# New instruction orders for a gated block-sparse linear layer with LoRA mixture, on one core

## The chip, the core and the metric

The kernel runs on one core of one Trainium2 chip. The metric is the device time of one execution in microseconds, the median of several runs. The core has a matrix engine (TensorE, PE in the rows; PEld is its weight load), VectorE (DVE), ScalarE (ACT), GpSimd (POOL), and a sync engine (SP) whose queue issues all DMAs here.

## The reference, cut to what matters

```python
xn = layernorm(x)                                  # x: 2048 rows of 1024, float32
s = xn @ (weight * blocks_on(mask)).T + bias       # mask in blocks of 32 x 32; a block is on if its sum is > 0
base = xn @ W_org.T
q = mean_over_rows(xn) @ Wq.T                      # one per batch; 2 batches of 1024 rows
coeffs = softmax(q @ lora_keys.T / sqrt(128))      # 8 experts
delta = sum_e coeffs[e] * (xn @ lora_down[e]) @ lora_up[e]
out = x + s * silu(base + delta)
```

## The kernel before, in words

The rows are cut into 16 tiles of 128. Two row tiles make a group u, so 8 groups; groups 0 to 7 multiply with the masked weight (s), and "groups" 8 to 15 are the same rows again, multiplied with W_org plus the low-rank update of their batch. Matrices are held as a high and a low part in fp32r, and a product is three matmuls (lines 1011 to 1013) per 128 rows of the inner dimension, twelve per product. From group 3 on a 2 x 2 block product is done with seven products instead of eight (Strassen in Winograd's form), so sums of operand blocks have to be made: `S u.j` of the rows (into s_raw), `T s.c.j` of the weights (T1 to T4, into b_raw or temp).

Each engine runs a list of steps written out by hand as text in `ORDER` (line 108 on): one string each for SP, PE, ACT, DVE and POOL. A step waits on semaphores for what it needs; the engine goes through its list in order, so a step that waits holds all behind it. A step of one kind may stand in DVE's list or POOL's; the counters are made from the lists.

The steps that matter here, with their lines:

- SP: `LX t` loads row tile t (512 KB, L886), `LM q` mask quarter q (1 MB, L894), `LW q.i` weights of quarter q (512 KB for q 0 and 1, 1 MB for 2 and 3, L899), `LI`, `LK`, `LY` bias, query weights and keys, `RS` stores normalised rows, `LT`/`LG` load transposed or stored rows, `ST` stores blocks, `LD`, `LE`, `LU` load what the low-rank stages need. `LX6` waits for the transposes of tile 4 (L881 to L883).
- DVE: `SN t` row statistics (four instructions, L1326 to L1330), `CA` one half of a mask quarter's sums (L1340), `CB` block flags (L1347), `CM` flags of all rows out of PSUM (L1355), `W q.pc` a weight piece times its flags (L1360), `V`, `VB` the low part of a row or weight operand (L1394), `R t` row-tile sums for the mean (L1374), `N t` normalises a transposed tile (L1369, L1370), `QC n` takes a finished block out of PSUM (L1467 or L1477), `T` (L1380), `S` (L1385), `LN t.half` normalises half a tile (L1335).
- POOL: `SR t` the reciprocal root (L1546), `LN` (L1552), `XR t` the same for tiles 6 to 15, two instructions (L1558, L1560), `W` (L1566), `S` (L1571), `T` (L1591).
- ACT: `CA` (L1198), `TC` rows out of PSUM (L1164), `H`, `HB` the high part of a row or weight operand (L1221, L1235), `X t` row statistics for tiles 6 to 15 (L1172 to L1175), `BA`, `BC` spread a row's statistics (L1183, L1192).
- PE: 29 idle transposes first (L1030), `TX t.half` transposes (L1048), `CP q` spreads the block flags (L1040), `K` (L1064), `BP t` transposes the statistics (L1057), `P n` product n (115 of them), `E` products of the low-rank stages. P0 to P3 are plain float32 products straight from the masked weights (L1110).

P0 needs TC0.0 and the weight pieces W0.0 to W0.3, these need CM0, this CP0, this CB0, and this both halves of mask quarter 0. P1 needs TC1.0, and so on. P11 takes the PSUM bank that QC3 empties. The first T sums work on four pieces of 512 columns at once, so on 2048 columns:

```python
def t_operands(s, c, j):
    cs = slice(0, 4) if s == 0 else slice(c, c + 1)
    tmp, r = temp[:, cs, :], b_raw
```

T0.0.3 comes first, then T0.0.1, then T0.0.2, then T0.0.4, each waiting for the one ahead (`t_waits`).

Of the kernel before, what the change touches and what calls it, by code (L numbers as in the profile page):

```python
# [97 lines left out]
def order_of(text):  # L98
# [16 lines left out]
    LD0.0.1 LD0.1.2 LE0.0.1 LE0.1.1 LE0.1.0 LD0.0.2 RS14 LE0.0.3 LD0.3.0 LE0.1.3 ST58 LD0.1.3 LD0.2.0 ST56 LE0.0.2
    LE0.1.2 LE0.2.0 LD0.2.1 LE0.3.0 LD0.3.1 LD0.3.2 ST55 LD0.2.3 ST57 LG9.0 LE0.2.1 LD0.2.2 LB0 LB2 LE0.3.3 LE0.3.1
    LE0.2.3 LE0.2.2 RS15 LB3 LD0.3.3 LG10.0 LE0.3.2 LG9.1 LR0 LR1 LR2 LG10.1 LB1 LR3 LG11.0 LB4 ST60 LR5 ST64 LR4
    LG11.1 ST66 LB6 ST67 ST65 LB7 LR6 LB8 LB5 LB10 LB9 ST70 LR8 LR9 LR7 ST72 LG12.0 LB12 LR10 LG12.1 ST73 LU1.1.0
    LR11 LB11 LU1.1.1 ST77 LU1.7.0 ST74 LU1.7.1 LR13 LB14 LD1.0.0 LU1.3.0 LB13 LU1.3.1 ST80 ST79 LR12 LR14 LU1.2.0
    LB15 LU1.2.1 LD1.0.1 LD1.1.0 LE1.0.0 LD1.1.2 LD1.1.1 LR15 LE1.1.0 LD1.1.3 LD1.0.3 LD1.0.2 LE1.0.1 LD1.3.0  # L120
    LE1.1.1 LE1.0.3 LD1.2.0 LE1.1.3 LE1.0.2 ST83 ST84 LG13.0 LE1.1.2 LD1.2.2 LE1.3.0 LE1.2.0 LD1.3.1 LD1.2.1 LE1.3.1
    LE1.2.1 LD1.3.3 LB19 LD1.3.2 LE1.2.3 LE1.3.3 LB16 ST85 LE1.2.2 LD1.2.3 LB17 LE1.3.2 LR16 LG13.1 ST86 LG14.0 LR19
    LB18 LR18 LG14.1 LG15.0 LR20 ST88 LR17 ST92 LB20 ST93 LG15.1 LB22 ST94 LB21 LR22 LR23 LR21 LB23 ST95 ST100 LR24
    ST101 LB27 LB25 LB24 ST98 ST102 LB26 LR28 LR25 LR27 LB28 LR29 LR26 LB30 ST105 LR31 LB29 LR30 ST107 ST108 LB31
# [7 lines left out]
    E0.1.4 E0.0.3 E0.1.3 E0.2.1 E0.3.1 E0.2.2 E0.3.2 E0.2.6 E0.3.6 E0.2.5 E0.3.5 E0.2.7 E0.3.7 E0.2.4 E0.3.4 E0.2.3
    E0.3.3 P59 P60 P61 P62 P63 P64 P65 P66 P67 P68 P69 P70 P71 P72 P73 P74 P75 P76 P77 P78 P79 P80 P81 P82 P83 P84
    P85 P86 E1.0.1 E1.1.1 E1.0.2 E1.1.2 E1.0.6 E1.1.6 E1.0.5 E1.1.5 E1.0.7 E1.1.7 E1.0.4 E1.1.4 E1.0.3 E1.1.3 E1.2.1
    E1.3.1 E1.2.2 E1.3.2 E1.2.6 E1.3.6 E1.2.5 E1.3.5 E1.2.7 E1.3.7 E1.2.4 E1.3.4 E1.2.3 E1.3.3 P87 P88 P89 P90 P91
    P92 P93 P94 P95 P96 P97 P98 P99 P100 P101 P102 P103 P104 P105 P106 P107 P108 P109 P110 P111 P112 P113 P114
# [7 lines left out]
    PB6.1 D2 H39 GE0 QS42 H35 QO44 BC15 QS43 H44 H42 H37 QS47 H38 H45 D3 H41 H43 H40 QS49 QO51 QS50 H48 H47 QS53 H46
    US0.7.1 US0.1.0 US0.7.0 US0.1.1 U0.1.1 US0.3.1 QS55 U0.1.0 U0.3.1 US0.3.0 U0.3.0 US0.2.0 U0.5.0 U0.2.0 US0.2.1
    U0.2.1 QO57 U0.6.1 U0.5.1 ES0.0.0 U0.6.0 ES0.1.0 H55 U0.7.1 U0.7.0 HB1.0.0 ES0.0.1 U0.4.0 ES0.1.1 U0.4.1 ES0.0.3
    GE1 ES0.1.3 HB1.0.1 HB1.1.0 HB1.2.1 HB1.2.0 ES0.2.0 HB1.1.1 HB1.3.0 ES0.3.0 HB1.3.1 ES0.2.1 HB1.4.1 HB1.0.3 H53
    HB1.4.0 ES0.3.1 HB1.0.2 ES0.2.3 H54 ES0.3.3 HB1.5.0 H50 HB1.5.1 HB1.1.2 HB1.2.2 HB1.2.3 HB1.6.0 HB1.1.3 H49
    HB1.3.3 HB1.3.2 HB1.6.1 QS59 HB1.4.2 HB1.5.2 H51 HB1.5.3 HB1.4.3 H52 HB1.6.3 HB1.6.2 QS62 H59 QS64 H60 H57 QF60
    QS63 H58 H56 QF64 QO66 QS68 H61 H62 H63 QF65 QS70 H64 H66 QF67 QS71 H68 H67 H65 H70 QF70 QO72 QF73 H69 H73 H71  # L150
    QS75 H72 QF74 H74 QS77 QF77 H75 QO79 H76 QS78 US1.1.1 QF80 US1.1.0 U1.1.1 U1.1.0 US1.7.0 US1.7.1 QS81 US1.3.0
    QS83 US1.3.1 QF83 U1.5.0 U1.3.1 U1.5.1 U1.6.1 QF84 US1.2.0 US1.2.1 QO85 U1.2.1 U1.2.0 U1.6.0 U1.4.0 U1.4.1
    U1.3.0 ES1.0.0 QF86 U1.7.0 ES1.1.0 U1.7.1 ES1.0.1 HB2.0.0 ES1.1.1 ES1.0.3 ES1.1.3 HB2.2.0 HB2.1.0 HB2.2.1
# [1486 lines left out]
```

## Time and profile before

| what | value |
|---|---|
| median of 3 runs | 433.43 us (433.14 to 433.71) |
| the profiled execution's span, first to last instruction | 427.9 us |
| median less that span, what lies around it | 5.5 us |
| mean granted TensorE clock | 0.991 |
| PE / DVE / ACT / POOL busy | 414.2 / 382.6 / 240.8 / 52.7 us |

The profile comes from one execution; no total time of its own stands beside its span, so the difference above is taken to the median of the runs. A clock of 1.00 is TensorE's 2.4 GHz level, 0.50 its 1.2 GHz level. A PE that is called busy may be running at the lower one, and its busy time counts plain transposes as well as products.

### The profile page before, as it was taken

What the parts mean: (1) busy time and instruction counts of PE and PEld (TensorE: products, weight loads), DVE (VectorE), ACT (ScalarE), POOL (GpSimd) and SP (SyncE); (2) the same over time, 40 slices, a digit from 0 to 9 for tenths busy, and PEclk for the clock granted to TensorE, in tenths of its full rate; (3) what the DMA queues carried; (4) which work ended last, traced back from release to release, by engine and by line L of the source; (5) the groups of instructions that cost most, each with busy time, mean ns of one, the idle gap of its engine ahead of it and who ended that gap; (6) DMA issues with size and microseconds to landing.
All of it is one profiled execution on the core that took longest, in us unless ns stands there. A gap on an engine that the chain in (4) does not pass through costs nothing.

```text
span 427.9 us, 6112 instructions
## 1 busy us (share of the span) xinstructions
PE 414.2 (97%) x1857; PEld 336.1 (79%) x1857; DVE 382.6 (89%) x592; ACT 240.8 (56%) x427; POOL 52.7 (12%) x61
## 2 busy tenths in 40 slices
...
GB/s 299 408 409 185 125 146 303 312 225 288 221 306 313 300 289 163 364 379 303 295 382 268 61 123 196 170 369 360 295 368 371 352 100 124 94 227 236 189 249 162
DMA packets 45280, 110.51 MB, mean 258 GB/s; under 512 B 4928, under 2 KB 6208, under 8 KB 44480
## 3 DMA queue, kind: packets, MB, share of 16 engines
...
## 4 chain that ended last, share of the span: by engine, by line
PE 36%; DMA 6%; DVE 6%; issue 4%; ACT 2%; SPq 1%; DVEq 0%; ACTq 0%
PE psA L1011 12%; PE psA L1012 12%; PE psA L1013 12%; DMA b_hi<-d_dram 2%; DMA d_snaps<-d_dram 1%; DMA b_raw<-in_up_dram 1%; DMA s_in<-s_dram 1%; DMA xres<-in_x_nat_dram 1%; DVE cst L1509 1%; DVE a_lo L1394 1%; DVE b_lo L1394 1%; DVE b_raw L1404 1%; SPq L974 0%; DVE cst L1477 0%; ACT cst L1295 0%
## 5 line engine op out<-in xcount | busy, mean ns | idle before, releaser
L1011 PE MATMUL psA<-b_hi,a_hi 128*128 128x512 f32 (+1 forms) x444 | 173.4, 391 | 0.6 <-ACT snaps L1279 0.6
L1013 PE MATMUL psA<-b_hi,a_lo 128*128 128x512 f32 (+1 forms) x444 | 172.1, 388 | 0.0
L1012 PE MATMUL psA<-b_lo,a_hi 128*128 128x512 f32 (+1 forms) x444 | 172.0, 387 | 0.0
L1011 PEld LDWEIGHTS psA<-b_hi,a_hi 128*128 128x128 f32 x444 | 83.4, 188 | 18.4 <-ACT snaps L1279 1.3
L1013 PEld LDWEIGHTS psA<-b_hi,a_lo 128*128 128x128 f32 x444 | 83.4, 188 | 17.3
L1012 PEld LDWEIGHTS psA<-b_lo,a_hi 128*128 128x128 f32 x444 | 83.4, 188 | 16.4
L1394 DVE TENSOR_TENSOR b_lo<-b_raw,b_hi 128x512 fp32r<-128x512 f32 (+2 forms) x78 | 59.6, 790 | 0.2 <-ACT b_hi L1235 0.2
L1235 ACT ACTIVATE b_hi<-b_raw 128x512 fp32r<-128x512 f32 (+2 forms) x66 | 44.7, 716 | 20.4 <-DVE b_raw L1401 5.1
L1279 ACT ACTIVATE snaps<-psA 128x512 f32<-128x512 f32 x39 | 23.1, 591 | 39.6 <-PE psA L1013 39.6
L1221 ACT ACTIVATE a_hi<-s_raw 128x512 fp32r<-128x512 f32 x52 | 31.7, 623 | 15.3 <-DVE s_raw L1385 13.6
L1394 DVE TENSOR_TENSOR a_lo<-s_raw,a_hi 128x512 fp32r<-128x512 f32 x52 | 35.1, 689 | 1.0 <-ACT a_hi L1221 0.8
L1221 ACT ACTIVATE a_hi<-xq 128x512 fp32r<-128x512 f32 x43 | 26.2, 622 | 13.4 <-PE psA L1013 8.2
L1394 DVE TENSOR_TENSOR a_lo<-xq,a_hi 128x512 fp32r<-128x512 f32 x43 | 29.2, 686 | 2.5 <-ACT a_hi L1221 2.5
L1509 DVE TENSOR_TENSOR cst<-cst,s_in 128x512 f32<-128x512 f32 x31 | 21.3, 688 | 9.0 <-DMA s_in<-s_dram 4.9
L1477 DVE TENSOR_TENSOR cst<-psA,snaps 128x512 f32<-128x512 f32 x37 | 25.2, 686 | 2.0 <-issue 1.3
L1011 PE MATMUL psA<-b_hi 128*128 128x512 f32 x64 | 25.0, 390 | 0.9 <-DMA b_hi<-d_dram 0.9
L1012 PE MATMUL psA<-b_lo,b_hi 128*128 128x512 f32 x64 | 24.9, 389 | 0.0
L1013 PE MATMUL psA<-b_hi 128*128 128x512 f32 x64 | 24.9, 389 | 0.0
L1515 DVE TENSOR_TENSOR cst<-cst,xres 128x512 f32<-128x512 f32 x30 | 20.5, 688 | 4.7 <-DMA xres<-in_x_nat_dram 4.0
L1295 ACT ACTIVATE cst<-cst 128x512 f32<-128x512 f32 x23 | 14.4, 626 | 13.6 <-DVE cst L1477 12.6
L1374 DVE TENSOR_REDUCE xpart<-xq 128x8 f32<-128x1024 f32 x16 | 19.2, 1212 | 0.0
L1110 PE MATMUL psA<-b_raw,xq 128*128 128x512 f32 x32 | 17.3, 696 | 1.6 <-POOL b_raw L1566 1.6
...
## 6 DMA issues: line engine op xcount, KB each, us to landing
b_hi<-d_dram SPq DMA_DIRECT2D x24, 512.0 KB, 5.8
xn_dram<-xq SPq DMA_DIRECT2D x16, 512.0 KB, 5.4
...
xq<-xn_dram SPq DMA_DIRECT2D x16, 512.0 KB, 5.2
...
```

Source lines behind the costliest of these rows:

```text
L1011: nc.tensor.matmul(ps, l_hi, r_hi, start=first, stop=False, skip_group_check=True)
L1012: nc.tensor.matmul(ps, l_hi, r_lo, start=False, stop=False, skip_group_check=True)
L1013: return nc.tensor.matmul(ps, l_lo, r_hi, start=False, stop=over, skip_group_check=True)
L1110: ins = nc.tensor.matmul(bank, a_quarter(0, i[0], i[2])[:, c * P:(c + 1) * P], w_raw(W_OPS.index(op))[:, c, :], start=c == 0 and first, st ...
L1221: nc.scalar.activation(a_hi[:, m % ARING, :], a_source(m), ACT.Copy).then_inc(act_hi, 1)
L1235: nc.scalar.activation(b_hi[:, hi_of.get(op, op), b_piece(s, op, pc), :], b_source(s, op, pc), ACT.Copy)\
L1279: nc.scalar.activation(snap(n), bank_of(n), ACT.Copy).then_inc(act_post, 1)
L1374: nc.vector.tensor_reduce(xpart[:, t, :], x_tile(t // 2, t % 2).rearrange("p (k r) -> p k r", r=P), AX.X, ALU.add).then_inc(dve_R, 1)
L1394: nc.vector.tensor_tensor(lo, raw, hi.bitcast(F32), ALU.subtract).then_inc(dve_lo, 1)
L1477: nc.vector.tensor_tensor(cst_of(n), bank, snap(copied), ALU.add).then_inc(dve_post, 1)
L1509: nc.vector.tensor_tensor(cst_of(n), cst_of(n), s_in[:, j % 4, :], ALU.mult).then_inc(dve_post, 1)
L1515: nc.vector.tensor_tensor(cst_of(n), cst_of(n), xres[:, j % 4, :], ALU.add).then_inc(dve_res, 1)
```

## The change

All five lists are set anew; nothing else is touched. PE's products keep their order, P0 to P114 and the E steps; what changes among them is where transposes, CP, K, BP and G stand. SP, PE and ACT have the same steps as before. 18 steps move from DVE to POOL: LN0.0, 1.1, 2.0, 2.1, 3.0, 3.1, 4.0, 4.1, W0.3, W2.0, T0.0.1, T0.0.2, S3.3, S4.2, S13.4, S14.1, S14.4, S15.3. Six move from POOL to DVE: W0.0, LN1.0, W3.0, S3.4, DT0.2, S15.1. Below, the head of each list; the rest is set anew in the same manner.

```diff
 SP
-    LX0 LX2 LM0 LX1 LX3 LW0.0 LW0.1 LM1 LX4 LW1.1 LW1.0 LM2 LM3 LI LW2.0 LK LY LX5 RS2 LW3.0 ST2 RS0 LX6 LX8 RS1 RS4
+    LX2 LX0 LM0 LW0.0 LX1 LW0.1 LM1 LX3 LW1.0 LW1.1 LM2 LW2.0 LI LX4 LM3 LK LW3.0 LX5 LY RS1 RS0 LX6 LX8 RS2 ST2
...
 PE
-    TX0.0 TX0.1 CP0 P0 TX1.0 TX1.1 CP1 TX2.0 TX2.1 P1 P2 CP2 TX3.0 P3 TX3.1 K P4 CP3 TX4.0 P5 TX4.1 P6 P7 P8 P9 P10
-    P11 TX5.0 TX5.1 P12 BP6 P13 P14 P15 P16 BP7 BP8 P17 P18 BP9 P19 P20 P21 P22 P23 BP10 BP11 P24 P25 P26 P27 BP12
+    TX0.0 CP0 TX0.1 P0 TX1.0 TX1.1 TX2.0 CP1 P1 TX2.1 P2 P3 CP2 TX3.0 P4 TX3.1 P5 P6 K CP3 P7 TX4.0 TX4.1 P8 P9
+    P10 P11 TX5.0 TX5.1 P12 P13 P14 P15 P16 BP6 BP7 P17 P18 P19 P20 BP8 P21 P22 BP9 P23 P24 BP10 BP11 P25 P26
...
 ACT
-    TC0.0 CA0.0 TC0.1 H4 H6 HB0.0.2 CA1.1 CA1.0 TC1.0 H2 H0 TC1.1 HB0.0.0 HB0.0.3 HB0.1.0 CA2.1 CA2.0 TC2.0 TC2.1
-    HB0.1.1 HB0.0.1 H1 TC3.0 H3 CA3.0 TC3.1 H5 HB0.7.0 H8 HB0.2.0 H7 X6 TC4.0 H10 TC4.1 H9 H11 BA6 TC5.0 X8 HB0.4.0
+    CA0.0 TC0.0 TC0.1 CA1.0 CA1.1 TC1.0 H0 TC2.0 HB0.0.3 H6 HB0.0.1 TC1.1 H2 HB0.1.0 CA2.1 HB0.0.0 CA2.0 HB0.0.2
+    TC2.1 HB0.1.1 H4 H1 H5 CA3.0 H7 TC3.0 H3 HB0.7.0 TC3.1 HB0.2.0 H8 X6 TC4.0 H10 TC4.1 BA6 X8 H11 TC5.1 X7 H9
+    HB0.6.0 HB0.4.0 TC5.0 BA7 BC6 BC7 X9 BA8 X10 BA9 X11 H12 BC8 H13 H15 HB0.5.0 HB0.3.0 BA10 PB3.0 BC9 BA11 H14
...
 DVE
-    SN0 SN2 LN0.0 CA0.1 SN1 CB0 CM0 SN3 W0.1 W0.2 W0.3 LN1.1 LN2.0 LN2.1 V4 CB1 CM1 SN4 V2 V0 R1 W1.1 LN3.0 LN3.1
-    CB2 VB0.0.2 LN4.1 VB0.0.0 VB0.0.3 CA3.1 LN4.0 CM2 V1 VB0.0.1 W2.0 QC3 V3 CB3 KD VB0.1.1 QC2 VB0.1.0 CM3 SN5 R2
-    R0 VB0.7.0 V5 V6 VB0.2.0 QC6 QC7 R3 T0.0.3 V8 LN5.0 V10 V7 T0.0.1 V9 T0.0.2 T0.0.4 QC12 VB0.4.0 QC14 V11 R4
-    VB0.6.0 N6 QC13 R5 N7 R6 S3.2 N8 S3.3 QC15 R7 QC18 QC19 V12 N9 VB0.3.0 V13 V14 QC22 V15 QC23 BD V16 DT0.1 R8
-    PB3.1 GA0 DT0.4 S4.1 VB0.5.0 V17 V19 V18 S4.3 V20 S4.2 DT0.3 N10 S4.4 QC28 N11 VD0 V21 QC31 V23 V22 V26 N12 V25
+    SN0 SN2 CA0.1 CB0 CM0 W0.0 W0.1 W0.2 SN1 LN1.0 CB1 CM1 V0 SN3 W1.1 VB0.0.1 V2 VB0.0.3 R1 VB0.1.0 VB0.0.0 CB2
+    VB0.0.2 VB0.1.1 QC2 CM2 V1 CA3.1 SN4 CB3 V3 V6 R0 V4 VB0.7.0 V5 KD CM3 W3.0 SN5 VB0.2.0 V8 T0.0.3 QC3 QC7
+    LN5.0 V10 R4 V7 R3 R2 QC6 V11 T0.0.4 QC12 QC13 V9 VB0.6.0 VB0.4.0 N7 N6 QC15 QC18 R6 S3.2 QC14 R5 N8 QC19
+    V12 S3.4 V15 V13 N9 VB0.3.0 V14 S4.1 QC22 QC23 BD V16 PB3.1 R8 V17 DT0.1 VB0.5.0 DT0.2 V19 DT0.3 V20 S4.4
...
 POOL
-    SR0 LN0.1 SR2 SR1 W0.0 LN1.0 W1.0 SR4 SR3 W3.0 XR6 SR5 LN5.1 XR8 XR7 XR9 S3.1 XR11 XR10 S3.4 XR12 DT0.2 XR13
-    XR14 S5.4 XR15 S7.2 EG0.1.3 T1.0.1 T1.0.4 EG0.3.3 T1.2.1 S9.2 S11.3 EG1.1.3 T2.0.1 T2.1.2 T2.2.3 S15.1 QR102
+    SR0 LN0.0 SR2 LN0.1 LN2.0 LN2.1 W0.3 SR1 LN1.1 W1.0 SR3 LN3.1 LN3.0 W2.0 SR4 LN4.0 LN4.1 SR5 XR6 LN5.1
+    T0.0.1 T0.0.2 XR7 XR8 XR9 S3.1 S3.3 XR10 XR11 S4.2 XR12 XR13 XR14 XR15 S5.4 S7.2 EG0.1.3 T1.0.1 T1.0.4
+    EG0.3.3 T1.2.1 S9.2 S11.3 EG1.1.3 T2.0.1 T2.1.2 T2.2.3 S13.4 S14.1 S14.4 S15.3 QR102
```

## Rows read from the trace of the kernel before

**Rows 1.** Busy time by stretch: length, each engine (instructions), granted clock, DMA share, GB/s.

```profile
13.60:20.50 6.90, 6.05 (x7) 2.46 (x8) 5.27 (x13) 2.82 (x5) 1.46 (x2) 0.51 1.02 411
...
63.60:103.40 39.80, 39.80 (x182) 32.97 (x181) 39.08 (x43) 34.86 (x64) 11.13 (x17) 1.00 0.82 291
```

**Rows 2.** Timeline of PE: a product from 48.11 us, and BP7, BP8 behind P16.

```profile
48.11 0.39 PE L1011 MATMUL psA<-b_hi,a_hi 128*128 128x512 f32 x1
...
50.83 0.39 PE L1011 MATMUL psA<-b_hi,a_hi 128*128 128x512 f32 x1
...
73.74 0.60 PE L1057 MATMUL psM<-ident,bcst 128*128 128x128 f32 x4
```

**Rows 3.** Who PE waited for (us, times, longest): late waits, first and last.

```profile
PE psA L1011 <- DMA b_hi<-d_dram: 0.9, 1, 0.9
...
PE psA L1011 <- DMA d_snaps<-d_dram: 0.2, 1, 0.2
```

**Rows 4.** Timeline of PE, 0 to 26 us: start, duration, instructions, [idle before].

```profile
12.61 0.24 PE L1040 MATMUL psM<-bmx,sel 128*128 128x16 bf16 x4 [3.48 <-DVE bmx L1347]
14.45 6.66 PE L1110 MATMUL psA<-b_raw,xq 128*128 128x512 f32 x8 [1.59 <-POOL b_raw L1566]
...
22.88 3.60 PE L1110 MATMUL psA<-b_raw,xq 128*128 128x512 f32 x8
```

**Rows 5.** Timeline of DVE, 0 to 26 us: CA0.1, CB0, CM0.

```profile
9.32 1.22 DVE L1340 TENSOR_REDUCE cnt<-masks 128x1 f32<-128x1024 int32 x1 [1.34 <-DMA masks<-in_mask_dram]
...
12.30 0.17 DVE L1347 SCALAR_TENSOR_TENSOR bmx<-cnt,diag 128x16 bf16<-128x16 f32 x1
12.89 0.23 DVE L1355 COPY bmask<-psM 128x64 f32<-128x64 f32 x1 [0.43 <-PE psM L1040]
```

**Rows 6.** Timeline of POOL, 0 to 26 us: W0.0.

```profile
13.25 1.05 POOL L1566 TENSOR_TENSOR b_raw<-b_raw,bmask 128x512 f32<-128x512 f32 x1 [0.24 <-DVE bmask L1355]
```

**Rows 7.** DMA issues LW0.0 (3.12), LM1 (4.09), LX6 (42.88): KB, us to landing.

```profile
b_raw<-in_weight_dram SPq DMA_DIRECT2D x1, 512.0 KB, 10.0
...
masks<-in_mask_dram SPq DMA_DIRECT2D x1, 1024.0 KB, 12.8
...
x_nat_sb<-in_x_nat_dram SPq DMA_DIRECT2D x1, 512.0 KB, 3.3
```

**Rows 8.** Timeline of ACT: the first of quarter 1's two mask sums.

```profile
16.89 1.06 ACT L1198 ACTIVATE masks<-masks 128x1024 f32<-128x1024 int32 x1
```

**Rows 9.** Timeline of DVE: V9, T0.0.4, VB0.5.0.

```profile
60.57 0.69 DVE L1394 TENSOR_TENSOR a_lo<-psM,a_hi 128x512 fp32r<-128x512 f32 x1
...
63.64 2.29 DVE L1380 TENSOR_TENSOR b_raw<-b_raw 128x2048 f32<-128x2048 f32 x1 [0.19 <-issue]
...
101.10 2.29 DVE L1394 TENSOR_TENSOR b_lo<-b_raw,b_hi 128x2048 fp32r<-128x2048 f32 x1
```

**Rows 10.** Timeline of POOL: S sums beside DVE's row sums, one SBUF step, several.

```profile
86.21 1.29 POOL L1571 TENSOR_TENSOR s_raw<-xq,s_raw 128x512 f32<-128x512 f32 x1
...
124.43 1.62 POOL L1571 TENSOR_TENSOR s_raw<-xq,s_raw 128x512 f32<-128x512 f32 x1 [10.70 <-DVE s_raw L1385]
...
384.31 1.87 POOL L1571 TENSOR_TENSOR s_raw<-xq 128x512 f32<-128x512 f32 x1 [36.02 <-DMA xq<-xn_dram]
```

**Rows 11.** Timelines of ACT (X6, HB0.6.0, TC) and POOL (XR6's two steps, LN5.1).

```profile
46.81 1.04 ACT L1172 ACTIVATE x_nat_sb<-x_nat_sb 128x1024 f32<-128x1024 f32 x1
...
68.69 1.90 ACT L1235 ACTIVATE b_hi<-b_raw 128x2048 fp32r<-128x2048 f32 x1
70.76 0.59 ACT L1164 ACTIVATE xq<-psM 128x512 f32<-128x512 f32 x1
...
49.55 0.75 POOL L1558 TENSOR_SCALAR var<-ssq 128x1 f32<-128x1 f32 x1 [5.11 <-ACT x_nat_sb L1175]
50.38 0.55 POOL L1560 TENSOR_TENSOR stat<-var,neg_half 128x1 f32<-128x1 f32 x1
...
51.55 0.77 POOL L1552 TENSOR_SCALAR x_nat_sb<-x_nat_sb,stat 128x512 f32<-128x512 f32 x1
```

More of the change, by code:

```diff
@@ L115 @@
[L115 to L124, printed above, removed]
@@ L132 @@
[L132 to L136, printed above, removed]
@@ L144 @@
[L144 to L153, printed above, removed]
@@ new lines @@
+    LU0.1.0 LG8.0 LU0.1.1 LU0.7.0 LU0.7.1 LE0.1.0 LE0.0.0 LU0.3.0 LD0.0.0 LU0.3.1 ST46 ST52 ST49 LU0.2.0 LD0.1.0
+    LU0.2.1 ST51 LD0.0.2 LD0.0.1 LD0.1.1 ST56 LD0.0.3 LE0.0.1 LD0.1.2 LE0.1.1 LD0.2.0 LE0.1.3 LE0.0.3 LD0.3.1
+    LD0.1.3 LE0.0.2 LE0.1.2 LD0.3.0 LE0.2.0 LD0.2.2 LD0.2.1 LE0.3.1 LE0.2.1 LE0.3.0 ST55 ST57 LD0.3.2 LD0.3.3
+    LD0.2.3 LE0.2.3 LE0.3.3 LE0.2.2 LE0.3.2 LG10.0 LG9.0 LR0 ST58 RS15 LG9.1 LR1 LR2 LB0 LG10.1 LB1 LB5 LB2 LR3
+    LB3 ST60 LB4 LG11.0 ST65 LR5 ST64 LG11.1 LR4 LB6 ST66 LG12.0 ST67 LR6 LR8 LB8 LB7 LB9 ST72 LR7 LG12.1 LR9
@@ new lines @@
+    LB10 ST70 LB11 LR10 LB12 LU1.1.0 ST73 LU1.1.1 ST74 LB13 ST77 LU1.7.0 LR12 LR11 LU1.7.1 LB14 LD1.0.0 LU1.3.0
+    LU1.3.1 LD1.1.0 ST79 LR13 LR15 LR14 LU1.2.0 LU1.2.1 ST80 LB15 LD1.1.1 LE1.0.0 LD1.0.1 LE1.1.0 LE1.0.1
+    LD1.0.3 LD1.0.2 LD1.3.0 LD1.1.2 LE1.0.3 LE1.1.1 LE1.0.2 LE1.1.3 LD1.1.3 LD1.3.1 LD1.2.0 LE1.1.2 LE1.2.1
+    LE1.2.0 ST86 LE1.3.0 LD1.2.1 LG14.0 LD1.2.2 LG13.0 LE1.3.1 LD1.3.3 LE1.2.3 LD1.3.2 LB19 LE1.3.3 LD1.2.3
+    LE1.2.2 ST84 LE1.3.2 LR17 LB17 LR18 LR19 ST85 LR16 LG13.1 ST83 LB18 LG14.1 LG15.0 LB16 LG15.1 LB22 LB20 LB21
@@ new lines @@
+    LB23 ST92 ST88 LR21 ST93 LR20 ST94 ST95 LR23 LR22 ST98 LB26 LR24 LB24 LR27 ST100 ST101 LR25 LB28 ST102 LB30
+    LB25 LB27 LR26 LR29 LB31 ST105 LB29 LR28 LR31 ST107 LR30 ST108 ST111 ST112 ST113 TS0 TS1
+    """,
+    """
+    TX0.0 CP0 TX0.1 P0 TX1.0 TX1.1 TX2.0 CP1 P1 TX2.1 P2 P3 CP2 TX3.0 P4 TX3.1 P5 P6 K CP3 P7 TX4.0 TX4.1 P8 P9
+    P10 P11 TX5.0 TX5.1 P12 P13 P14 P15 P16 BP6 BP7 P17 P18 P19 P20 BP8 P21 P22 BP9 P23 P24 BP10 BP11 P25 P26
+    P27 BP12 BP13 P28 P29 P30 P31 P32 P33 P34 BP14 P35 P36 P37 P38 BP15 G0 P39 P40 P41 P42 P43 P44 P45 P46 P47
```

93 lines of the change are left out of this document (54 added, 39 removed).

## The prediction, made before the changed kernel was seen

> **What bounds the kernel now.** I read busy time by stretch first, then PE's waits, then the first 25 us engine by engine, and last the places where the new order makes VectorE (DVE) wait for GpSimd (POOL). In the steady part PE is busy all the time at a granted clock of 1.00 [rows 1]; a product's twelve matmuls take 2.72 us, 48.11 to 50.83 [rows 2], and no order makes that shorter. What is left to win lies early, or in waits. The late waits are five, from 0.9 down to 0.2 us, in all 2.2 us [rows 3]. The start is dearer: PE waits 3.48 us for the mask's block flags and 1.59 for the first masked weights, and P0, the first real product, then takes 6.66 us where P1, the same work, takes 3.60 (eight matmuls, a start every 0.43) [rows 4]. P0 lies in 13.6 to 20.5 us, where the granted clock was 0.51, the 1.2 GHz level; P1 ran at 2.4 GHz [rows 1, 4]. After P1 starts, the list has no PE wait before the low-rank stage [rows 3]. So what P1 gains reaches the end if everything that feeds PE comes as much earlier. DVE is the engine that may not: 39.08 of 39.8 us busy in 63.6 to 103.4 [rows 1].
>
> **The start, step by step.** In the old order DVE does SN1 between CA0.1, which ends at 10.54, and CB0 at 12.30: 1.7 us in the way. CP0 follows at 12.61, CM0 at 12.89 [rows 4, 5], POOL's W0.0 from 13.25 takes 1.05 [rows 6], P0 starts 0.15 later. The weights are no earlier: W00, issued at 3.12, lands 10.0 us later, at 13.1 [rows 7]. Both chains are cut. M0 lands at 9.3, where DVE's wait for it ends [rows 5], and stays third in the queue. From W00 (13.1) to M1 (issued at 4.09, 12.8 us later: 16.9) three half megabytes land [rows 7], 1.27 us each. W00 now lands next behind M0, at 10.6, W01 at 13.1 instead of 14.4, M1 at 15.6. X0 and X2 swap, which makes SN0 one tile (1.27) later; DVE's idle 1.34 us ahead of CA0.1 [rows 5] hides that, and without it the mask's chain would pay it in full.
>
> New chain: CA0.1 ends at 10.54, CB0 at once, CP0 0.3 later at 10.9, CM0 ends at 11.4, W0.0, now DVE's, takes 0.69 like any two-input step of 512 columns [rows 9], P0 at 12.2 instead of 14.45. TC0.0 stands behind one mask sum on ACT and is ready by 11.1. P0's third quarter wants W0.2 at 13.9, DVE has it then (W01 at 13.1); POOL's W0.3 is due at 14.8 and ends at 14.3. I allow 0.1.
>
> P0's clock: in the old run PE did 0.24 us of CP0 between TX0 and 14.45, and the clock fell near 13.6 [rows 1, 4]. In the new one CP0 and TX0.1 come at 10.9 to 11.6 and P0 from 12.2, so I take it to hold 2.4 GHz, and P0 ends at 15.7. Now SN1 is late: behind W0.2, 13.9 to 15.6; then SR1 0.55 and LN1.1 0.77 on POOL, as the same operations take in [rows 11]; TX1 at 17.0, TX2.0 until 18.1. CP1 stands ahead of P1: M1 at 15.6, ACT's two sums from there, 1.15 each with their short second part [rows 8], CB1, CP1 at 18.35, TC1.0 until 18.5, P1 at 18.65. The old P1 started at 22.88 with TX2.1 (0.43) done, which now follows it. Gain: 22.88 - 18.65 - 0.43 - 0.1 = 3.7 us.
>
> To P16 that lead meets one near deadline: QC3, which empties P11's PSUM bank, now stands behind W3.0, VB0.2.0 and T0.0.3 on DVE; counting the single steps I find it ready about 1 us ahead of P11, an estimate. Bias, keys and X4 go back in the queue by several us, but their users (QC2, K, SN4) stand behind DVE's and PE's backlog; that costs nothing while the backlog lasts, and at most the 1.27 us of a tile without it.
>
> **GpSimd's part.** 18 steps leave DVE for POOL, 6 come back. Three of 2048 columns go (2.28 each [rows 9]) and one comes; of the small ones ten more go than come, at 0.5 to 0.7. DVE is relieved of about 10 us, some 8 of them before 100 us. That removes no PE wait by itself; it pays for PE's lead. Most of POOL's new steps have long cover, T0.0.1 and T0.0.2 have not. T0.0.4 stays on DVE and needs T0.0.2; behind it in DVE's order stand QC12, QC13, V9 and VB0.6.0; on ACT HB0.6.0 waits for T0.0.4, and HB0.4.0, TC5.0 and BA7 stand behind that; and PE's BP7, right behind P16, waits for BA7.
>
> Price of a POOL sum of 512 columns: 1.29 us beside DVE's row sums and PSUM steps, 1.62 with one two-input SBUF step beside it, 1.87 at the dearest [rows 10]. No row shows 2048 columns. Below, four weight pieces, 4 x 1.05 = 4.2 [rows 6]; above, 4 x 1.87 = 7.5. I take 4 x 1.29 = 5.2, and 0.3 once for V7, the one SBUF step of that kind that DVE's new order has there among QC, R and V steps fed from PSUM.
>
> Start of T0.0.1: LX6 waits for TX4.1, which moves behind P7. Four products, K and transposes after the new P4 that is 44.1 (LX6 issued at 44.4, in the old run at 42.88). X6 lands 3.3 us later [rows 7], its statistics take 2.7 on ACT (46.81 to 49.55), XR6 1.4, LN5.1 0.8 [rows 11]: 52.7. T0.0.2 ends at 52.7 + 10.4 + 0.3 = 63.4. DVE waits for it with nothing else to do by some 5 us. Then T0.0.4 2.3 [rows 9], HB0.6.0 and HB0.4.0 1.9 each, TC5.0 and BA7 about 0.5 each [rows 11]: BP7 at 70.5. PE wants it at 70.1 (the old one at 73.74 [rows 2], less 3.7): 0.4 lost. Next in line is VB0.5.0 for P28: from T0.0.4 at 63.64 to its end at 103.39 [rows 9] took 39.8 us and now has about 3 us less ahead of it, so 100.2; P28, twelve products on, wants it near 101.
>
> The Trainium skill (GPSIMD Engine Reference, 4.1 Engine selection) puts elementwise work on a tile on VectorE, since two-input steps are about twice as slow on GpSimd. The rows agree, 1.29 to 0.69 [rows 9, 10]; by that rule the moves lose wherever GpSimd sets the end, which is rival three.
>
> **Sum.** 3.7 - 0.4 = 3.3 us. The late 2.2 us I leave as they are; new orders there may take away all of it or add as much. The span of 427.9 becomes 424.6; the median lies 5.5 above the profiled span (433.43), so 430.1.
>
> **Rivals.** One: the clock falls before P0. PE works less between 8 and 10 us than it did, as TX0.1 has moved behind CP0, and nothing excludes an earlier fall. Then P0 takes 6.5 from 12.2, TX1 and TX2.0 follow from 18.7, in part at half speed, P1 starts near 21.0: gain 1.45, so 432.0. The Trainium skill (TensorE: Matmul & The Clock Gate, Part 1: The HAM clock gate) has the monitor's window run freely, not from the kernel's start; the one trace here cannot show that, and by that rule this case could come and go between executions.
>
> Two: POOL's sums at the middle row, 1.62 x 4 = 6.5 each. T0.0.2 ends at 65.7, BP7 is 2.7 late, gain 1.0: 432.4. For it speaks that any shift puts other DVE steps beside them; against it, that DVE stands idle while POOL is late and so stops disturbing it.
>
> Three, the other side: the same place at the dearest row, 7.5 each. T0.0.2 ends at 67.7, BP7 is 4.7 late, 1.0 slower than now: 434.4. It is slower from the point where T0.0.2 ends after 66.7, and every us from there costs one.
>
> Four: the lead is real and a later wait takes it back, since DVE has 0.7 us to spare in forty [rows 1] and PE's demands on it all come earlier: 433.4. Against it stand the 8 us that DVE gives to POOL.
>
> **Chances.** Forecast 0.52 (its own range 428.5 to 431.2: the sums at 4.2 to 5.8, late waits by a us or so); clock 0.18; middle row 0.12; dearest row 0.11; taken back 0.07. Leaving out the dearest row's worse half and the far ends of the others, the range is 428.2 to 433.8. 0.2% of the time, 0.87 us, is about what a measurement can tell from no change. Faster: 0.51 of the forecast, 0.16 of the clock, 0.08 of the middle row: 0.75. Slower 0.12 (the dearest row, a little of the last). Same 0.13.
>
> **What would show it.** Right: P0 at about 12.2 with a start every 0.43, P1 near 18.7, POOL's two sums of 2048 columns at 5 us each with the second ending near 63, a DVE pause of some 5 us ahead of T0.0.4, no PE wait over 0.5 us between P1 and 150 us. Wrong: a start every 0.86 in P0; M0 landing later than 9.3 with the weights right behind it; sums of 6 us and more with a PE wait at L1057; QC3 late for P11; new waits over 1 us around the two low-rank stages (190 to 230 and 305 to 345 us).

## The result, and the profile after

| what | before | after |
|---|---|---|
| median | 433.28 us (4 runs, 430.26 to 433.71) | 425.69 us (4 runs, 424.75 to 427.35) |
| ratio of the times | | 0.9873, 95% interval 0.9834 to 0.9913 |
| span of the profiled execution | 427.9 us | 423.6 us, its own time 425.27 |
| PE / DVE / ACT / POOL busy | 414.2 / 382.6 / 240.8 / 52.7 us | 413.8 / 379.4 / 239.9 / 74.3 us |

The time lies below the forecast of 430.1 us and below its range. The profiled span fell by 4.3 us where 3.3 were forecast, and the medians by 7.6: the two do not tell the same, and that is the first thing the experiments had to settle.

The changed file has four lines more ahead of the code, so L1110 of before is L1114 here. Who PE waited for after (us in total, times, longest), beside [rows 3]:

```profile
PE psA L1052 <- POOL x_nat_sb L1556: 1.6, 1, 1.6
PE psA L1034 <- POOL ident L1532: 1.6, 1, 1.6
PE psM L1044 <- DVE bmx L1351: 1.0, 1, 1.0
PE psA L1015 <- DVE a_lo L1398: 1.0, 2, 0.8
PE psA L1114 <- DVE b_raw L1364: 0.2, 1, 0.2
```

The late waits of before that [rows 3] leave out are these three:

```profile
PE psA L1011 <- ACT snaps L1279: 0.6, 1, 0.6
PE psM L1071 <- DVE kqs L1436: 0.3, 1, 0.3
PE psA L1011 <- DVE a_lo L1394: 0.2, 1, 0.2
```

All five, 2.2 us, are gone; two others for a_lo, 1.0 us in all, have come. At the start, the wait for the block flags (L1044) fell from 3.48 us to 1.0 and that for the weights (L1114) from 1.59 to 0.2 [rows 4]. The first 23 us of PE after:

```profile
10.66 0.26 PE L1044 MATMUL psM<-bmx,sel 128*128 128x16 bf16 x4 [1.03 <-DVE bmx L1351]
10.77 1.09 PE L1052 MATMUL psA<-ident,x_nat_sb 128*128 128x128 f32 x4
12.05 6.04 PE L1114 MATMUL psA<-b_raw,xq 128*128 128x512 f32 x8 [0.18 <-DVE b_raw L1364]
17.92 1.04 PE L1052 MATMUL psA<-ident,x_nat_sb 128*128 128x128 f32 x8
...
19.33 3.68 PE L1114 MATMUL psA<-b_raw,xq 128*128 128x512 f32 x8
```

P0 starts at 12.05 instead of 14.45, P1 at 19.33 instead of 22.88; TX2.1 (0.43), done ahead of the old P1, follows the new one. The gain at P1 is 22.88 - 19.33 - 0.43 = 3.1 us. P0 still takes 6.04 us. Busy time by stretch after, columns as in [rows 1] (the last but two is the granted clock):

```profile
6.80:13.60 6.80, 3.98 (x20) 2.42 (x19) 5.59 (x15) 2.34 (x4) 5.75 (x7) 0.73 0.99 358
13.60:20.50 6.90, 6.90 (x26) 3.73 (x25) 3.10 (x10) 3.38 (x6) 3.26 (x4) 0.77 1.03 423
63.60:103.40 39.80, 39.75 (x183) 32.62 (x182) 37.51 (x40) 35.75 (x65) 11.64 (x17) 1.00 0.84 284
```

The clock at its 1.2 GHz level has moved forward in part, from 13.6 to 20.5 us (0.51 in before) into the stretch ahead of it, and still lies under P0. DVE has 2.3 us to spare in the forty from 63.6 where it had 0.7. DVE at the start (CA0.1, W0.2, SN1, LN1.0, CB1), and at T0.0.4 and VB0.5.0:

```profile
9.00 1.21 DVE L1344 TENSOR_REDUCE cnt<-masks 128x1 f32<-128x1024 int32 x1
...
13.00 0.69 DVE L1364 TENSOR_TENSOR b_raw<-b_raw,bmask 128x512 f32<-128x512 f32 x1 [0.50 <-DMA b_raw<-in_weight_dram]
13.61 1.28 DVE L1330 BATCH_NORM_STATS2 nat_stats<-x_nat_sb 128x6 f32<-128x512 f32 x2
...
16.04 0.55 DVE L1339 TENSOR_SCALAR x_nat_sb<-x_nat_sb,stat 128x512 f32<-128x512 f32 x1 [0.66 <-POOL stat L1550]
17.73 0.18 DVE L1351 SCALAR_TENSOR_TENSOR bmx<-cnt,diag 128x16 bf16<-128x16 f32 x1 [1.14 <-ACT masks L1202]
...
62.70 2.29 DVE L1384 TENSOR_TENSOR b_raw<-b_raw 128x2048 f32<-128x2048 f32 x1 [1.22 <-PE psA L1017]
...
99.97 2.28 DVE L1398 TENSOR_TENSOR b_lo<-b_raw,b_hi 128x2048 fp32r<-128x2048 f32 x1
```

The releaser named at 62.70 is not the one: T0.0.4 waits for T0.0.2, and that ends on POOL at 62.50. POOL's two sums of 2048 columns after:

```profile
52.69 4.78 POOL L1595 TENSOR_TENSOR temp<-temp,b_raw 128x2048 f32<-128x2048 f32 x1
57.60 4.90 POOL L1595 TENSOR_TENSOR b_raw<-b_raw 128x2048 f32<-128x2048 f32 x1
```

And PE at BP6 and BP7, where the forecast saw a wait of 0.4 us [rows 2], and at the first matmul of P28, which needs VB0.5.0; neither row names a wait:

```profile
70.32 0.60 PE L1061 MATMUL psM<-ident,bcst 128*128 128x128 f32 x4
...
102.40 0.47 PE L1015 MATMUL psA<-b_hi,a_hi 128*128 128x512 f32 x1
```

### The profile page after: what moved, and what is told of

Same layout as the page of the kernel before. It is cut to its first block, busy times and chain, and to the rows that moved or that the text cites. A ratio compares the mean times of both kernels' runs of the same rounds, so it can differ in the third digit from the quotient of the medians.

```text
span 423.6 us, 6111 instructions
## 1 busy us (share of the span) xinstructions
PE 413.8 (98%) x1857; PEld 336.3 (79%) x1857; DVE 379.4 (90%) x580; ACT 239.9 (57%) x427; POOL 74.3 (18%) x73
## 4 chain that ended last, share of the span: by engine, by line
PE 92%; DVE 3%; DMA 1%; issue 1%; ACT 0%; DVEq 0%
PE psA L1015 29%; PE psA L1017 28%; PE psA L1016 28%; PE psA L1114 4%; DMA a_raw<-in_up_dram 1%; PE psM L1052 1%; PE psM L1061 1%; PE psM L1068 0%; DVE cst L1519 0%; DVE cst L1513 0%; DVE temp L1418 0%; DVE cnt L1344 0%; PE psA L1052 0%; DVE cst L1499 0%; ACT a_raw L1246 0%
## 5 line engine op out<-in xcount | busy, mean ns | idle before, releaser
L1398 DVE TENSOR_TENSOR b_lo<-b_raw,b_hi 128x512 fp32r<-128x512 f32 (+2 forms) x78 | 58.7, 783 | 1.3 <-ACT b_hi L1239 1.1
L1398 DVE TENSOR_TENSOR a_lo<-s_raw,a_hi 128x512 fp32r<-128x512 f32 x52 | 36.9, 722 | 0.6 <-ACT a_hi L1225 0.4
L1398 DVE TENSOR_TENSOR a_lo<-xq,a_hi 128x512 fp32r<-128x512 f32 x43 | 30.2, 709 | 1.8 <-ACT a_hi L1225 1.8
L1513 DVE TENSOR_TENSOR cst<-cst,s_in 128x512 f32<-128x512 f32 x31 | 22.4, 723 | 6.7 <-DMA s_in<-s_dram 2.9
L1519 DVE TENSOR_TENSOR cst<-cst,xres 128x512 f32<-128x512 f32 x30 | 21.5, 724 | 2.6 <-DMA xres<-in_x_nat_dram 1.6
L1580 POOL TENSOR_TENSOR b_raw<-b_raw,worg_sb 128x512 f32<-128x512 f32 x3 | 4.4, 1473 | 101.3 <-DMA worg_sb<-in_w_org_dram 52.9
```

Source lines behind the costliest of these rows:

```text
L1398: nc.vector.tensor_tensor(lo, raw, hi.bitcast(F32), ALU.subtract).then_inc(dve_lo, 1)
L1513: nc.vector.tensor_tensor(cst_of(n), cst_of(n), s_in[:, j % 4, :], ALU.mult).then_inc(dve_post, 1)
L1519: nc.vector.tensor_tensor(cst_of(n), cst_of(n), xres[:, j % 4, :], ALU.add).then_inc(dve_res, 1)
```

## The experiments

### The level: what lies around a span

Both kernels were run again, unchanged.

> The kernel before, unchanged, to see the span of each of its executions. Theory A: the time of an execution lies about 1.7 us above its own span, as in the four runs of the changed kernel (425.27 us for a span of 423.6), and the profile of before, with its span of 427.9 us, was of an execution shorter than the three timed ones; then runs of about 433.4 us have spans near 431.7, runs near 430 have spans near 428, and what differs is inside the execution. Rival B: some 5.5 us lie around the span of this kernel; then runs of 433.4 us have spans of 427.9.

> The changed kernel once more, beside the kernel before on the same chip. If theory A holds for both kernels, its times again lie 1.7 us above its spans. If the gain of the median is the 4.3 us by which the profiled spans differ, the ratio lies near 0.990; if it is the 7.6 us by which the medians differed, near 0.982.

> The changed kernel again, on the same chip as the three others, to compare with: 4.5 us below the kernel before, spans 422.7 to 426.2, no PE wait over 1 us between 25 and 300 us.

Theory A holds. In each of these executions, of both kernels, the time lies 1.7 to 1.9 us above its own span: 430.04 for 428.2, 424.47 for 422.7. Twelve runs of before gave 428.69 to 432.69 us, 80 further runs of it beside the experiments 428.29 to 433.89 with a median of 430.4, and only five of these above 433. The kernel after gave 424.47 to 427.91 in 16 runs (median 426.0). Two comparisons of the kernels with more runs put the ratio at 0.9891 (0.9869 to 0.9913) and 0.9887 (0.9851 to 0.9924), which is 4.7 to 4.9 us. So executions of one kernel spread over 3 to 5 us, the three first runs of before lay at the upper end, and the profiled one (its own time must have been near 427.9 + 1.8 = 429.7) in the lower half. Two things are seen to differ between executions. The second mask quarter, for which ACT waits ahead of CA1, landed at 15.24 us in after_third and at 16.53 and 16.63 in two runs below that ask for it in the same place; that this makes part of the spread is not shown, as P1 came at 19.37, 19.33 and 19.08 there. The other is the clock: in after, after_again and after_third the 29 idle transposes, which start at 1.57 in all three, took 5.81, 5.00 and 5.92 us, the granted clock from 6.8 to 20.5 was 0.75, 0.88 and 0.75, P0 took 6.04, 5.26 and 6.22, P1 started at 19.33, 18.64 and 19.37, and the spans were 423.6, 422.7 and 423.6. So among these three some 0.7 us at P1 go with the clock. Why the first three runs were all long stays open; no trace of them exists.

### The start, one part at a time

```diff
 start_only, on the orders of before
-SP   LX0 LX2 LM0 LX1 LX3 LW0.0 LW0.1 LM1 LX4
+SP   LX0 LX2 LM0 LW0.0 LX1 LW0.1 LM1 LX3 LX4
-DVE  SN0 SN2 LN0.0 CA0.1 SN1 CB0 CM0 SN3 W0.1 W0.2 W0.3 LN1.1
+DVE  SN0 SN2 LN0.0 CA0.1 CB0 CM0 W0.0 W0.1 SN1 W0.2 W0.3 SN3 LN1.1
-POOL SR0 LN0.1 SR2 SR1 W0.0 LN1.0
+POOL SR0 LN0.1 SR2 SR1 LN1.0
```

> The orders of before with the start of the changed kernel alone: W00 ahead of X1 and X3 in the queue, CB0, CM0 and W0.0 ahead of SN1 on DVE; nothing else moves to GpSimd. Theory S: the two shortened chains are the gain; P0 starts near 12.2 us, P1 some 3 us earlier than 22.9, and about 3 us of that reach the end: span 3 us below that of before, the late waits of 2.2 us stay. Rival G: DVE cannot keep up without the steps that went to GpSimd; the lead of P1 is taken back by PE waits before 110 us, and the span falls by less than 1 us.

Theory S fell: the ratio to before was 1.0018 (0.9998 to 1.0037). P0 did come at 12.25, but P1 only at 21.95; before_again, without the edit, has it at 22.20. On DVE:

```profile
16.91 1.29 DVE L1326 BATCH_NORM_STATS2 nat_stats<-x_nat 128x6 f32<-128x512 f32 x2 [1.32 <-DMA x_nat<-in_x_nat_dram]
...
19.06 1.00 DVE L1335 TENSOR_SCALAR x_nat<-x_nat,stat 128x512 f32<-128x512 f32 x2
19.97 0.69 DVE L1394 TENSOR_TENSOR a_lo<-xq,a_hi 128x512 fp32r<-128x512 f32 x1
20.57 0.17 DVE L1347 SCALAR_TENSOR_TENSOR bmx<-cnt,diag 128x16 bf16<-128x16 f32 x1
```

SN3 stands ahead of LN1.1 and CB1 in the old list and waits for X3, which the new queue brings last; LN2 and V4 then hold CB1 until 20.57 where the changed kernel has it at 17.73. That is not rival G either, which put the loss between P1 and 110 us. The new place of X3 needs SN3 behind CB1, as the change has it, and LN2 out of the way.

```diff
 queue_old, on the changed kernel
-SP   LX2 LX0 LM0 LW0.0 LX1 LW0.1 LM1 LX3 LW1.0
+SP   LX2 LX0 LM0 LX1 LX3 LW0.0 LW0.1 LM1 LW1.0
 x0_first, on the changed kernel
-SP   LX2 LX0 LM0
+SP   LX0 LX2 LM0
```

> The changed kernel with its weights W00 and W01 behind X1 and X3 in the queue again, all else as changed. The prediction's two chains: W00 lands near 13.1 instead of 10.0 to 10.4, so P0 starts near 14 instead of 12; SN1 stands behind W0.2 on DVE, W01 lands near 14.4 instead of 13, so SN1, LN1.0 and TX1 come 1.4 us later, and P1 about 1.5 us; span 1 to 1.5 us above the changed kernel. Rival: P1 is set by the mask's second quarter, which lands as before; then P1 is late by under 0.5 us and the span within 0.5.

> The changed kernel with X0 ahead of X2 in the queue, as before. The trace of after shows M0 landing at 8.1 and CA0.1 starting at 9.0, behind SN2 and SN0. Theory: the swap is what holds the mask's chain; with X0 first CA0.1 starts near 8.3 and P0 0.5 to 0.8 us earlier, but P1 waits for SN1's chain and the second mask quarter and does not move, so the span stays within 0.3 us. Rival: P1 moves with P0, span 0.6 us less.

queue_old: P0 at 13.96, P1 at 20.92, ratio 0.9955 (0.9932 to 0.9978). The weights' place in the queue is worth 1.6 us at P1 against the 19.33 of after, and by the ratio, 0.9955 for 0.9891, some 2.7 us in the time, more than expected. PE also waited 0.72 us for VB0.5.0 at 104.68 there, with which its trace accounts for 2.3. x0_first: CA0.1 starts at 8.52 as M0 lands, P0 at 11.62, P1 at 18.88, ratio 0.9898 (0.9861 to 0.9936), the same as after. M0's chain is no longer what P1 waits for; so the swap of X0 and X2, which does delay CA0.1 to 9.00, costs nothing.

```diff
 warm_hold, on the changed kernel: idle(n) issues n of the idle transposes
-            for _ in range(WARM): nc.tensor.matmul(psA[:, ACC - 1, 0:P], ident, ident, ...)
+            idle(39)
...
+                if st == ("CP", 0): idle(8)
+                if st == ("P", 0): idle(6)
```

> The changed kernel with idle transposes on PE wherever it waited ahead of P0: ten more at the head (39 instead of 29), eight ahead of CP0, six ahead of P0. Theory C: PE's gaps let the clock fall before or in P0; without them P0 holds 2.4 GHz and takes about 3.6 us instead of 5.3 to 6.0, but P1 gains only 0 to 0.7 us of it, since SN1 and the second mask quarter end at about 18.3 either way: P1 near 18.6, span 0 to 0.7 below the changed kernel. Rival one: the half clock sets P1, which starts 1.5 us earlier or more. Rival two: the clock falls whatever PE does there; P0 stays at 5.3 to 6.0.

The clock held. The two stretches of [rows 1] at the start, and PE, in warm_hold:

```profile
6.80:13.60 6.80, 5.89 (x45) 4.76 (x44) 5.33 (x13) 2.23 (x4) 4.16 (x6) 1.00 1.02 347
13.60:20.50 6.90, 5.81 (x26) 2.88 (x25) 3.70 (x10) 3.27 (x6) 3.82 (x4) 1.00 1.02 419
```

```profile
12.66 1.96 PE L1121 MATMUL psA<-b_raw,xq 128*128 128x512 f32 x4
14.84 2.03 PE L1121 MATMUL psA<-b_raw,xq 128*128 128x512 f32 x4 [0.22 <-DVE b_raw L1371]
17.73 1.22 PE L1059 MATMUL psA<-ident,x_nat_sb 128*128 128x128 f32 x8 [0.87 <-DVE x_nat_sb L1346]
...
103.77 0.47 PE L1015 MATMUL psA<-b_hi,a_hi 128*128 128x512 f32 x1 [1.38 <-DVE b_lo L1405]
```

P0 took about 4.2 us, and PE then waited 0.87 us for LN1.0 (L1346): what sets P1 is SN1's chain. P1 was at 19.33, the very time of after, in an execution whose loads came 1.1 us later (M1 at 16.53 for 15.44), so the held clock may have made up for that. The time did not move: ratio 0.9892 (0.9854 to 0.9930). Theory C holds for the time; that the clock is worth nothing at all at P1 is not shown, and the 0.7 us between the executions of the changed kernel speak against it. What was ahead of P1 came back at 103.77, as a wait for VB0.5.0.

### GpSimd's two sums

```diff
 t_on_dve, on the changed kernel
-DVE  QC6 V11 T0.0.4 QC12
+DVE  QC6 V11 T0.0.1 T0.0.2 T0.0.4 QC12
-POOL LN5.1 T0.0.1 T0.0.2 XR7
+POOL LN5.1 XR7
```

> The changed kernel with T0.0.1 and T0.0.2 back on DVE, right ahead of T0.0.4. Theory G: without GpSimd's two sums DVE is late; T0.0.4 starts about 3.4 us later than 62.7 (two sums of 2.28 each, less the pause of 1.2), BA7 and so BP7 are late by some 2 us, and the span is 2 to 3 us longer than that of the changed kernel. Rival S: the moves to GpSimd are worth nothing by themselves; the span stays within 0.5 us.

T0.0.4 starts at 65.52 instead of 62.70, and PE waits ahead of BP7:

```profile
72.10 0.81 PE L1061 MATMUL psM<-ident,bcst 128*128 128x128 f32 x4 [1.55 <-ACT xq L1168]
```

Ratio 0.9930 (0.9903 to 0.9958) against 0.9891 for the changed kernel on the same chip, 1.7 us. The intervals still overlap (0.9903 to 0.9913), and the medians, 427.21 and 426.29, differ by 0.9. So Theory G has the place, which the trace shows; the price is less than its 2 to 3 us and not known well.

### The two halves

Each kernel below takes the head of one set of five lists, and behind it what is left of the other set in its order; all steps are there once.

```diff
 head_after:  lists of after to LY, P6, TC2.1, CB3, LN4.1 (SP, PE, ACT, DVE, POOL), then before's
 tail_after:  lists of before to LY, P6, H8, CB3, W1.0, then after's
 front_after: lists of after to LT12, P31, H14, VB0.5.0, XR11, then before's
 late_after:  lists of before to LT12, P31, H14, VB0.5.0, DT0.2, then after's
 front_fix, on front_after
-POOL XR11 XR12 DT0.2 XR13
+POOL XR11 XR12 XR13 DT0.2
 late_fix, on late_after
-DVE  V15 QC23 BD ... DT0.4 S4.1 VB0.5.0
+DVE  V15 S4.1 QC23 BD ... DT0.4 VB0.5.0
-POOL S3.4 XR12 DT0.2 S4.2
+POOL S3.4 S4.2 XR12 DT0.2
```

> The lists of the changed kernel up to about 30 us (SP to LY, PE to P6, ACT to TC2.1, DVE to CB3, POOL to LN4.1, so with LN1.1, LN2, LN3, LN4, W0.3 and W2.0 on GpSimd), and behind that the order of the kernel before, T0.0.1, T0.0.2 and the S sums on DVE. Theory H: the start needs GpSimd's normalisations too, and with them its gain at P1 (3.1 us) reaches the end: P1 starts near 19, the span is about 3 us below that of the kernel before, the late PE waits stay near 2.5 us. Rival G: DVE without relief from 45 us on takes the lead back; span within 1 us of before.

> The other half: the lists of the kernel before up to about 30 us, behind that the order of the changed kernel. Theory L: the late PE waits (2.2 to 2.5 us before, 0.2 to 1.0 us after) go by the later orders alone; P1 starts near 22.5 as before, the span is 1 to 2 us below before, and with head_after the two gains add up to the 4.3 to 5.5 us of the whole change. Rival: the late waits go by the lead of PE's start only, or DVE, relieved too late, loses elsewhere; span as before or longer.

> The lists of the changed kernel up to about 105 us (SP to LT12, PE to P31, ACT to H14, DVE to VB0.5.0, POOL to XR11, so with T0.0.1 and T0.0.2 on GpSimd), and behind that the order of the kernel before. Theory F: what head_after lost between 41 and 48 us is gone, the lead of 3.1 us at P1 holds to 105 us and reaches the end, less late waits of 2.2 to 2.5 us as before: span 2.5 to 3.5 us below the kernel before. Rival: with PE 3 us earlier the old later orders wait more, and the gain at the end is under 1.5 us.

> The other half: the lists of the kernel before up to about 105 us (POOL to DT0.2), then the orders of the changed kernel. Theory L: the late PE waits of 2.2 to 2.5 us fall to about 1 us by the later orders alone, P1 as before near 22.5: span 1.2 to 2 us below the kernel before, and the two halves add up to the 4.3 to 5.5 us of the whole. Rival: the late waits stay or grow; span as before or longer.

> front_after with one step moved: XR13 ahead of DT0.2 on GpSimd, so that the 5.0 us in which PE waited for BP13 at 101 to 106 us go, and the half clock behind them. Theory F: the lead of 3.1 us at P1 reaches 110 us; behind it the old later orders wait as before or more (2.2 to 4.0 us), so the span is 1.5 to 3 us below the kernel before, 425.5 to 427. Rival: the lead meets another wait at once, and the span stays within 1 us of before.

> late_after with S4.1 earlier on DVE (behind V15) and S4.2 ahead of XR12 and DT0.2 on GpSimd, so that the 4.1 us in which PE waited at 103 to 107 us go. Theory L: the late waits stay under 0.6 us as in late_after, against 2.2 to 2.5 us before, with PE no later than before: span 1.5 to 2.5 us below the kernel before, near 426; with front_fix this adds up to the whole. Rival: the late waits were only gone because PE was 4 to 7 us late; now they come back to 2 us, and the span is as before.

By time all six miss their theory: head_after 1.0018 (0.9988 to 1.0048), tail_after 1.0148, front_after 1.0144, late_after 1.0127, front_fix 1.0070 (1.0040 to 1.0101), late_fix 1.0097 (1.0060 to 1.0133). Each has one new wait where the lists meet; one row of PE from each:

```profile
47.73 0.47 PE L1012 MATMUL psA<-b_hi,a_hi 128*128 128x512 f32 x1 [0.88 <-DVE b_lo L1395]
```

```profile
44.97 1.11 PE L1049 MATMUL psM<-ident,x_nat_sb 128*128 128x128 f32 x4 [6.11 <-DVE kq L1423]
```

```profile
106.46 0.66 PE L1058 MATMUL psM<-ident,bcst 128*128 128x128 f32 x2 [5.05 <-ACT bcst L1184]
```

```profile
107.53 1.08 PE L1058 MATMUL psM<-ident,bcst 128*128 128x128 f32 x4 [4.10 <-ACT bcst L1184]
```

```profile
105.08 0.77 PE L1012 MATMUL psA<-b_hi,a_hi 128*128 128x512 f32 x1 [3.05 <-DVE b_lo L1395]
```

```profile
113.80 0.80 PE L1012 MATMUL psA<-b_hi,a_hi 128*128 128x512 f32 x1 [4.00 <-ACT snaps L1280]
```

They stand in the order in which the kernels are named above. In head_after P1 came at 19.12, and the lead was lost in the forties: the old DVE list has KD early, PE's new one K late, so DVE stood 3.51 us at KD with VB0.7.0 behind it. PE's waits there are only 0.27 and 0.88 us; between them its clock was at the 1.2 GHz level, behind the small matmuls of K, CP3 and a row of transposes (columns as in [rows 1]):

```profile
43.00:45.00 2.00, 2.00 (x6) 1.59 (x5) 2.00 (x4) 0.00 (x0) 2.00 (x1) 0.50 0.67 203
```

Eight matmuls from 42.59 started 0.43 us apart instead of 0.23, which is 1.6 us more; with the waits that is 2.7 of a lead of about 3. In front_fix the sum d_raw, ahead of VB0.5.0 on DVE, waited 3.01 us for a load that the queue brings late. So a mixture says little on the time of a half, and whether the two gains add up by themselves stays open. Two things can be read from the traces all the same. The lead of the start does hold as far as the new lists go: front_fix has the transposes BP12 and BP13 at 101.43, the changed kernel at 101.76. And the late waits go with the later lists. PE's waits behind 110 us, summed from the rows of its timeline that carry one, without the seam at 113.80 of late_fix:

| later lists | late waits, us |
|---|---|
| of before | before 2.2, before_again 2.5, start_only 1.2, head_after 1.7, front_after 4.0, front_fix 2.3 |
| of after | after 1.0, after_again 0.2, after_third 1.0, x0_first 0.7, t_on_dve 0.6, queue_old 0.4, warm_hold 0.4, tail_after 0.8, late_after 0.3, late_fix 0.5, start_new 1.0, start_vb 0.7 |

The two rows come close (1.2 in start_only, 1.0 in after) and do not overlap. With the later lists of after the waits are small whether PE is early or late (the first E step starts at 190.57 in after, at 198.03 in late_fix); with those of before they are there whether it starts at 194.03 (before) or at 195.99 (front_fix). So the waits go with the later lists and not with the lead of the start; which steps in the lists do it is not shown.

### A version beyond both

```diff
 start_new, on warm_hold
-SP   LX2 LX0 LM0
+SP   LX0 LX2 LM0
-DVE  CA0.1 CB0 CM0 W0.0 W0.1 W0.2 SN1 LN1.0 CB1
+DVE  CA0.1 CB0 CM0 W0.0 W0.1 SN1 W0.2 LN1.0 CA1.1 CB1
-ACT  CA0.0 TC0.0 TC0.1 CA1.0 CA1.1 TC1.0
+ACT  CA0.0 TC0.0 TC0.1 CA1.0 TC1.0
-POOL LN2.0 LN2.1 W0.3 SR1 LN1.1
+POOL LN2.0 LN2.1 SR1 W0.3 LN1.1
 start_vb, on start_new
-DVE  PB3.1 R8 V17 DT0.1 VB0.5.0 DT0.2
+DVE  PB3.1 V17 VB0.5.0 R8 DT0.1 DT0.2
```

> The idle transposes of warm_hold, X0 first in the queue as in x0_first, and P1's own chain shortened: SN1 ahead of W0.2 on DVE, SR1 ahead of W0.3 on GpSimd, and of the second mask quarter one half summed by DVE (CA1.1) instead of both on ACT. Theory: with P0 at 2.4 GHz the end of LN1 and CP1 set P1, and each comes 1 us earlier: P1 at 17.5 to 18.3 instead of 18.6 to 19.3, and the span is 0.5 to 1.5 us below the changed kernel if DVE feeds the later products as much earlier. Rival: the lead shows at P1 and is given back by a DVE wait before 110 us; span within 0.4.

> start_new with VB0.5.0 moved ahead of R8 and DT0.1 on DVE (1.6 us earlier). Theory: the 1.10 us that PE waited at 102 us in start_new were VB0.5.0, the step that the prediction named as next in line; without it the start's lead reaches the end, and the span is about 1 us below start_new and the changed kernel, 422 or less where DMA is undisturbed. Rival: another step of DVE is late there, or the later waits take it; within 0.4 us of the changed kernel.

start_new: 424.96 us, ratio 0.9880 (0.9848 to 0.9912); start_vb: 425.45 us, 0.9888 (0.9847 to 0.9928). Neither can be told from the changed kernel. P1 was at 18.74 and 19.08 in executions whose second mask quarter landed late (16.63 in start_vb). The wait for VB0.5.0 that start_new has

```profile
103.23 0.47 PE L1015 MATMUL psA<-b_hi,a_hi 128*128 128x512 f32 x1 [1.10 <-DVE b_lo L1405]
```

is gone in start_vb, with 0.38 us at a BP step in its place and 0.65 of late waits, and its span of 423.7 is that of after. The theory has the place right, and the gain at the end is not to be seen in a spread of 3 us.

## Why the prediction was wrong, point by point

**The level.** The step that failed is "the median lies 5.5 above the profiled span (433.43), so 430.1". What lies around a span is 1.8 us; the other 3.7 were the distance between the profiled execution and three long ones. With 1.8 the same sum gives 424.6 + 1.8 = 426.4, which is 0.7 above the 425.69 measured; that it comes so near is in part luck, as the terms below missed in both directions. The gain as a ratio also had to be read against 430, not 433.

**The late waits.** "The late 2.2 us I leave as they are": they fell to 1.0, which gives 1.2 us of the 4.3. The prediction named them as open and gave them no term. The runs tie the change to the new later lists.

**The start.** P0 was forecast at 12.2 and came at 12.05, W0.2 at 13.9 and came at 13.00 when W01 landed (13.1 forecast for that). The step "so I take it to hold 2.4 GHz" failed: PE waited 1.60 us ahead of TX0.0 and 1.03 ahead of CP0, the granted clock was 0.73 in 6.8 to 13.6, and P0 took 6.04 us as in rival one. It took 5.26 and 6.22 in two further executions of the same kernel. The Trainium skill (TensorE: Matmul & The Clock Gate, Part 1: The HAM clock gate) has the monitor run freely of the kernel's start; that the same kernel's P0 differs by 0.96 us between executions, and its first 29 transposes by 0.92, agrees. But rival one's price, P1 at 21.0 and 1.45 us of gain, was too high as well: P1 came at 19.33, 18.64 and 19.37. The low stretch also began sooner and was partly spent in the waits, and TX1, TX2.0 and CP1 took 1.4 us behind P0 (17.92 to 19.33) where the rival has 2.3. Forecast for P1 was 18.65. The gain there is 3.1 us for 3.7. The claim that the swap of X0 and X2 is hidden holds at P1 (x0_first) and not at CA0.1, which waited behind SN0 to 9.00, though M0 was there at 8.11, where ACT's wait for it ends.

**GpSimd.** T0.0.1 started at 52.69 (52.7 forecast), the sums took 4.78 and 4.90 us (5.2), T0.0.2 ended at 62.5 (63.4), and BP7 lost nothing (0.4). DVE's pause there was 1.22 us, not 5, as it came to that place only at 61.48. DVE's relief also came to less than the prediction's 10 us: its busy time fell by 3.2 (382.6 to 379.4), and steps that stayed with it took longer, as a_lo from s_raw, 0.689 us on average before and 0.722 after. That DVE's own two sums would have cost PE 1.55 us at that very step is what t_on_dve shows. The middle and the dearest row, rivals two and three, did not come; next in line was VB0.5.0, as forecast: it ended at 102.25, P28 took it at 102.40 (100.2 and 101 forecast), so 0.15 us were left, and a further gain of the start (warm_hold, start_new) turned into a wait there. QC3 held nothing up.

**Sum.** 3.1 at P1, nothing lost at BP7, 1.2 in the late waits: 4.3 us, the difference of the two profiled spans; forecast 3.7 - 0.4 = 3.3. This adds up rows of two executions; no run has the start's gain, or that of the late waits, by itself at the end.
